# A gated cross-attention block with a mixture of experts: the pieces of one software-pipelined step in another sequence on four engines

## What was changed

Only the sequence of the calls in `pe_step`, `act_step`, `dve_step` and `pool_step` is different. The bodies of the called functions, their semaphore counts and their buffers are as before; the order in which SyncE issues its transfers is too.

```diff
@@ -1220,29 +1220,29 @@
                 if g is not None:
                     tile_pe(eng, g, n, expert)
 
+            if i < N:
+                up_b(eng, i, (0, 1))
             if i - 3 in LISTS:
                 count_pe(eng, i - 3)
             if i >= 3:
                 rank_b(eng, i - 3)
             if i < N:
-                up_b(eng, i, (0, 1))
+                up_b(eng, i, (2, 3))
+            if i + 1 < N:
+                tr1_b(eng, i + 1)
             if g is not None:
                 begin_pe(eng, g, expert)
-            if i < N:
-                up_b(eng, i, (2, 3))
             tile(0)
             tile(1)
             if i - 3 in LISTS:
                 list_pe(eng, i - 3)
             tile(2)
+            tile(3)
             if i < N:
                 down_b(eng, i, (0, 1))
-            tile(3)
+            tile(4)
             if i < N:
                 down_b(eng, i, (2, 3))
-            if i + 1 < N:
-                tr1_b(eng, i + 1)
-            tile(4)
             if 2 <= i < N + 2:
                 tr3_b(eng, i - 2)
             tile(5)
@@ -1258,29 +1258,30 @@
                 if g is not None:
                     tile_act(eng, g, n)
 
+            if i + 1 < N:
+                n1_b(eng, i + 1)
             if i < N:
                 gelu_b(eng, i, (0, 1))
+            if 1 <= i <= N:
+                n2_b(eng, i - 1)
+            if i < N:
+                gelu_b(eng, i, (2, 3))
             if g is not None:
                 begin_act(eng, g)
-            if i < N:
-                gelu_b(eng, i, (2, 3))
             tile(0)
-            if i + 1 < N:
-                n1_b(eng, i + 1)
             tile(1)
-            if 1 <= i <= N:
-                n2_b(eng, i - 1)
-            tile(2)
             if 2 <= i < N + 2:
                 n3_b(eng, i - 2)
+            tile(2)
             tile(3)
-            if i + 1 < N:
-                tr1ev_b(eng, i + 1)
             tile(4)
             if 2 <= i < N + 2:
                 high_b(eng, i - 2)
+            if i + 1 < N:
+                tr1ev_b(eng, i + 1)
+            tile(5)
+            if 2 <= i < N + 2:
                 tr3ev_b(eng, i - 2)
-            tile(5)
             tile(6)
             tile(7)
 
@@ -1291,6 +1292,8 @@
                 if g is not None:
                     tile_dve(eng, g, n)
 
+            if i + 2 < N:
+                xt_add_b(eng, i + 2)
             if i >= 3:
                 slots_b(eng, i - 3)
             if i - 3 in LISTS:
@@ -1298,22 +1301,20 @@
             if g is not None:
                 begin_dve(eng, g)
             tile(0)
-            if i + 2 < N:
-                xt_add_b(eng, i + 2)
             tile(1)
+            tile(2)
             if i - 3 in LISTS:
                 list_ev_dve(eng, i - 3)
+            if 1 <= i <= N:
+                x1_add_b(eng, i - 1)
             if i + 2 < N:
                 xt_stats_b(eng, i + 2)
-            tile(2)
-            if 1 <= i <= N:
-                x1_add_b(eng, i - 1)
             tile(3)
             if 1 <= i <= N:
                 x1_stats_b(eng, i - 1)
+            tile(4)
             if i < N:
                 xt2_add_b(eng, i)
-            tile(4)
             if i < N:
                 xt2_stats_b(eng, i)
             tile(5)
@@ -1322,36 +1323,36 @@
             tile(6)
             if 2 <= i < N + 2:
                 logit_b(eng, i - 2)
+            if 2 <= i < N + 2:
                 choose_b(eng, i - 2)
             tile(7)
 
         def pool_step(eng, i):
             g = tiles_of(i)
+
+            def tile(n):
+                if g is not None:
+                    scatter_c(eng, LISTS[g][0] + n)
 
             def rows(*ns):
                 if i >= 3:
                     scatter_b(eng, i - 3, ns)
 
-            def tile(n):
-                if g is not None:
-                    scatter_c(eng, LISTS[g][0] + n)
-
-            rows(0, 1, 2)
+            rows(0, 1, 2, 3)
             tile(0)
+            rows(4)
+            tile(1)
             if i + 2 < N:
                 norm_factors(eng, i + 2, mv1, rs1, st2.s1, st2.r1, st2.n1)
-            tile(1)
-            rows(3, 4)
+            rows(5, 6, 7)
             tile(2)
+            tile(3)
+            tile(4)
+            tile(5)
+            if i < N:
+                norm_factors(eng, i, mv2, rs2, st2.s2, st2.r2, st2.n2)
             if 1 <= i <= N:
                 norm_factors(eng, i - 1, mv3, rs3, st2.s3, st2.r3, st2.n3)
-            tile(3)
-            rows(5, 6)
-            tile(4)
-            if i < N:
-                norm_factors(eng, i, mv2, rs2, st2.s2, st2.r2, st2.n2)
-            tile(5)
-            rows(7)
             tile(6)
             tile(7)
 
```

## The computation

```python
xt = x_text + y
h = layernorm(xt, g_ffn, b_ffn)
h = jax.nn.gelu(h @ W1 + b1, approximate=False) @ W2 + b2
xt = layernorm(xt + h, g_norm_out, b_norm_out)
...
x = x + jnp.tanh(g_xattn[0]) * xt
...
x_flat = _layernorm(x).reshape(-1, Cc)
logits = jnp.einsum('tc,ec->te', x_flat, router_w)
top_w, top_idx = jax.lax.top_k(softmax(logits), 2)
h = relu(jnp.einsum('tc,efc->tef', x_flat, w1) + b1)
y = jnp.einsum('tef,ecf->tec', h, w2) + b2
x = x + jnp.tanh(g_ffn[0]) * weighted_sum_of_the_two_chosen(y)
```

## Where the time went without the edit

| what | before |
|---|---|
| time, median of 3 | 686.53 us (685.21 to 687.9) |
| the profiled execution: own time, span | 689.71 us, 687.9 us |
| TensorE busy | 462.8 us, 67% of the span |
| VectorE busy | 488.6 us, 71% |
| ScalarE busy | 278.7 us, 41% |
| GpSimd busy | 346.2 us, 50% |
| row scatter to XS (L914) | 64 of 979 ns each |
| result scatter to YP (L1144) | 71 of 974 ns each |

### One profiled run, no edit

The page is one execution under the profiler, slowest core; times in us unless marked ns, Lnnn a source line. Parts: engine busy times, 40 slices in busy tenths (PEclk is TensorE's granted clock), DMA queues, the critical chain, the costliest instruction groups (busy, mean ns, idle before and its releaser), DMA issues.

```text
span 687.9 us, 14472 instructions
## 1 busy us (share of the span) xinstructions
PE 462.8 (67%) x3710; PEld 336.9 (49%) x3710; DVE 488.6 (71%) x2923; ACT 278.7 (41%) x658; POOL 346.2 (50%) x438
## 2 busy tenths in 40 slices
PE   0526275577956877778576766959795767879940
PEld 0424245264553633558354442838484655757730
DVE  7948999999999999512478684756575747535538
ACT  5705264351644533321466552627261534334410
POOL 6997358374473730353322564564555656624420
PEclk9857597875878659775689876989897978989985
DMA  4000053725610000001600002020202122222137
GB/s 132 22 2 14 1 98 67 145 53 91 115 29 7 0 1 0 0 5 32 241 1 0 21 32 55 22 75 24 70 29 67 41 67 71 83 71 56 47 124 264
DMA packets 58742, 39.13 MB, mean 57 GB/s; under 512 B 40185, under 2 KB 52537, under 8 KB 58425
## 3 DMA queue, kind: packets, MB, share of 16 engines
q1 hardware_dynamic: 52912, 28.27, 16.9%
q0 software_dynamic: 4320, 8.92, 3.9%
q10 hardware_dynamic: 1448, 1.19, 0.7%
HBM read 26.22 MB, written 12.14 MB: 56 GB/s over the span
## 4 chain that ended last, share of the span: by engine, by line
DVE 33%; PE 28%; issue 12%; POOL 12%; DMA 8%; ACT 4%; SPq 2%; DVEq 0%; POOLq 0%; ACTq 0%
DVE top L388 8%; DVE Y L392 6%; DVE left_odd L392 5%; PE PS L745 5%; PE PS L767 3%; PE PS L1116 3%; POOL TOEP L1544 3%; DVE X L1153 2%; DMA XS<-XIN 2%; POOL YP L1144 2%; DVE Y L408 2%; PE PS L1099 2%; PE PS L1104 2%; DMA TOEP<-XS 2%; PE PS L1106 2%
## 5 line engine op out<-in xcount | busy, mean ns | idle before, releaser
L1144 POOL DMA_INDIRECT YP<-TOEP x71 | 69.2, 974 | 92.0 <-DVE TOEP L1091 57.5
L1130 DVE SCALAR_TENSOR_TENSOR TOEP<-PS,TOEP 128x512 f16<-128x512 f32 x71 | 49.1, 691 | 80.5 <-ACT TOEP L1126 80.5
L445 PE MATMUL PS<-ident,Y 128*77 128x128 f32 x256 | 45.7, 361 | 51.3 <-POOL Y L434 51.3
L914 POOL DMA_INDIRECT XS<-XIN x64 | 62.7, 979 | 24.8 <-issue 17.7
L445 PEld LDWEIGHTS PS<-ident,Y 128*77 128x77 f32 x256 | 44.2, 212 | 53.4 <-issue 48.4
L1126 ACT ACTIVATE TOEP<-PS 128x512 f16<-128x512 f32 x71 | 42.3, 596 | 54.5 <-PE PS L1106 53.4
L1106 PE MATMUL PS<-TOEP 128*128 128x128 f16 x284 | 61.8, 235 | 0.0
L1104 PE MATMUL PS<-TOEP 128*128 128x128 f16 x284 | 61.4, 235 | 0.0
L1105 PE MATMUL PS<-TOEP 128*128 128x128 f16 x284 | 60.6, 231 | 0.0
L1116 PE MATMUL PS<-TOEP 128*128 x284 | 56.2, 278 | 5.7 <-DVE TOEP L1138 4.6
L392 DVE MATCH_REPLACE8 Y<-top,Y 128x77 f32<-128x77 f32 x256 | 53.9, 220 | 0.0
(11 more groups left out here) (279 smaller groups left out, 1393.3 us busy)
## 6 DMA issues: line engine op xcount, KB each, us to landing
TOEP<-kpad SPq DMA_DIRECT2D x8, 1024.0 KB, 9.3
TOEP<-XS SPq DMA_DIRECT2D x71, 65.0 KB, 1.9
TOEP<-in_E SPq DMA_DIRECT2D x2, 2048.0 KB, 11.2
FO<-YP SPq DMA_DIRECT2D x8, 512.0 KB, 6.6
X<-in_x SPq DMA_DIRECT2D x8, 256.0 KB, 6.5
out<-X SPq DMA_DIRECT2D x8, 256.0 KB, 3.4
YP<-TOEP POOLq DMA_INDIRECT x71, 2.3
XS<-XIN POOLq DMA_INDIRECT x64, 2.4
```

The costliest lines, as they stand in the source:

```text
L445: last = nc.tensor.matmul(PS[0:G, 3, j * T:(j + 1) * T], A[:, h, j, :], ident[:, :], start=h == 0, stop=h == H - 1)
L914: nc.gpsimd.indirect_dma_start(out=XS.ap(), out_offset=bass.IndirectOffsetOnAxis(ap=slots[:, s, n:n + 1], axis=0), in_=xrow[:, s, n % GROU ...
L1130: nc.vector.scalar_tensor_tensor(out=hids_flat[:, j % HS_RING, 1, :], in0=PS[:, 4 + j % 2, :], scalar=0.0, in1=hids_flat[:, j % HS_RING, 0 ...
L1144: nc.gpsimd.indirect_dma_start(out=YP.ap(), out_offset=bass.IndirectOffsetOnAxis(ap=dest[:, j:j + 1], axis=0), in_=ys[:, j % YS_RING, :], ...
```

## On the chip

New time over old: 0.9554, so faster.

The changed kernel took 655.71 us, median of 4 (653.95 to 657.76), against 686.29 us for the kernel before on the same chip: a ratio of 0.9554, 95% interval 0.9517 to 0.959. That is 30.6 us less (0.0446 of 686.29), where 24 had been forecast; the time lies in the range. The profiled execution took 653.95 us, its span is 652.1 us.

What follows compares the result with a forecast made beforehand. No full engine bounds the steps: TensorE waits for loads behind late row scatters, and the MLP's first product waits behind the rank. About 18 plus 6 us off 686.5 gives 663 us, range 645 to 681 at 8 in 10.

Steps and rivals of the forecast that it cites:

- sign: Whole kernel: faster by over 0.5% at 0.86, within 0.5% at 0.06, slower at 0.08.
- this path: Boundaries of steps with tiles: rows behind tile 1 let the next list's loads run ahead, saving about 18 us.
- The second step: Steps without tiles: half the up-projection ahead of the rank hides 2.77 us in two or three steps, about 6 us.
- The warned case: Row scatters together fill four result buffers, holding VectorE and TensorE 4 us in six steps: about 710 us; slower 0.08.

## Review

### Why the prediction was right in sign and total, and where its terms were off

The main cause of the measured outcome is the place of the row scatters on GpSimd. Moving rows 3 to 7 of each group ahead, behind the second tile, and nothing else, took the kernel to 0.9632 of its time; by the ratio that is 25.4 us, where the whole change brought 30.6. The forecast named this path: the eighth row lands late, the next list's loads wait for it, TensorE waits for the loads. The trace before shows TensorE waiting 28.4 us for the loads from 320 us on; with the rows early that wait is gone, and with the whole change 1.5 us are left. With the whole change but the rows late, 16.6 us of it were back and the ratio was 0.9731.

Its size was put too low. The forecast took 18 us of 23.4 us of waiting in steps 5 to 10, on the ground that some of the gap was already filled with MLP work; its own 3 us at seven boundaries would have made 21, and its row left out 5.0 us of the same wait ahead of the last 23 tiles. With the rows early alone, steps 5 to 9 became 22.3 us shorter (in the traces, from the routing matmul of step 4 to that of step 9, 161.9 to 139.6 us) and the whole kernel 25.4. The waits were idle time of TensorE, so what the MLP filled had already been left out of them; nearly all of it came back as time.

The second step said that the first half of the up-projection, put ahead of the rank of the rows, would hide 2.77 us in each of two or three steps without tiles, 6 us in all. This is the step that failed: it misses the place and the size. Undoing the swap in the changed kernel cost 9 us (ratio 0.9684 for 0.9554), and adding it to the early rows gained 12 us (0.9455 for 0.9632). In the traces the only steps without tiles that have rows to rank, 3 and 4, gained 2.1 us by it in the changed kernel and 1.6 in the other: step 3 became 3.8 us shorter in both, and step 4 1.7 and 2.3 us longer. Steps 5 to 7, which have both MLP and tiles and for which the forecast gave it nothing, gained 9.2 and 7.0 us.

There it works in two ways. TensorE had waited, with nothing to do, for VectorE's choice of experts, 1.7 us in steps 6 and 7 and about 3 us in step 5; the up-projection now fills most of that wait. And the up-projection itself became shorter. In steps 5 to 7 of the changed kernel the swap took the wait from 6.4 to 1.1 us and the up-projection's busy time from 15.6 to 11.7 us, which makes the 9.2 us; with the early rows only, 6.1 became 0.6 and 16.1 became 13.5, 8.2 us for the 7.0 gained. The shorter time is the clock's: in step 6 with the early rows alone the half up-projection ran behind that wait at a granted clock of 0.57 (mostly 1.2 GHz) and took 3.38 us; ahead of the wait, straight behind the tiles, the clock is 1.00 (2.4 GHz) and it takes 1.94 us. But the wait does not always cost the clock: one step later in that kernel, behind the same 1.68 us, it was 1.00 and the same matmuls took 1.96 us. Over the four kernels that rank first it fell in four of the eight steps 6 and 7, and no run shows what decides. The Trainium skill, page "TensorE: Matmul & The Clock Gate", section "What's actually happening", states that the clock is throttled by default and that activity releases it; the traces agree in so far as the clock of 0.57 stood behind an idle stretch and 1.00 where work stood in its place, but 1.00 also stood behind half of the idle stretches.

The steps without tiles gained only 1.0 us from the whole change: steps 3 and 4 together gained 5.5 us, but steps 0 to 2 lost 4.6 to a new wait, which the forecast did not count. The new order brings VectorE's two subtractions over 128x4096 values, 4.42 us each, to the same moment as GpSimd's power of 128x4 values, which then takes 5.17 us instead of 1.44. Both long powers stand on the chain of waits: ScalarE's normalisation waits for them, and the second half of the GELUs stands behind that. With these subtractions moved elsewhere steps 0 to 2 took 51.1 us instead of 54.6, and the kernel took 0.9477 of the time before instead of 0.9554, with intervals that just touch. Step 4 gained nothing (18.6 us for 18.0). From 386 to 412 us the chain of waits runs through GpSimd alone, where row scatters of 0.96 us plus 0.3 us of issue now stand ahead of the norm powers; that this costs time was read from the chain and not tried by a run.

The warned case, row scatters in a block that fill the result buffers and give about 710 us, did not come: from 320 us on no wait of VectorE or TensorE for a result scatter is listed in the changed kernel, and steps 8 and 9, with eight scatters of each kind per step, shrank from 57.5 to 45.9 us.

The sum in shares of the time before: early rows 3.7%, up-projection first on top of them 1.8%, all other moves together minus 1.0%, which makes the 4.5% that were measured. That the other moves cost time is shown by the kernel with only the first two (0.9424 to 0.9487, the whole change 0.9517 to 0.959). By the traces the loss lies in steps 0 to 2 (49.8 us with only the two, 54.6 with the whole change) and 5 to 7 (85.9 and 88.4 us). Which of the moves cost how much was separated only for the subtractions. With the early rows alone one of the subtractions also met a power, which took 5.17 us, but there the power is not on the chain of waits.

The total fell within the range because the two gains were both larger than forecast and a loss that was not forecast took some of it back. The second gain was larger for a reason that the forecast did not have, so that part is luck.

### What to carry to other kernels

In a software pipeline, ask of each step which piece the next step's first load waits for, and put that piece as early in its engine's queue as its inputs allow: here one line of GpSimd's order was worth 3.7%. On an engine that takes its pieces in order, put ready work ahead of a piece that waits for another engine; on TensorE this can pay twice, since in half of the cases here the work behind the wait also ran at the lower clock. When pieces of several engines are put in a new order together, look in the trace for pairs that now meet, and try the moves one by one: two of them did better than all.

### What the runs showed of the hardware that was not expected

A wait of 1.7 us on TensorE, between tiles that ran at a granted clock of 1.00, was followed by 3.6 us at 0.57. The up-projection's four matmuls took 3.38 us there and 1.94 us at 1.00. It is not a rule: one step later a wait of the same length was followed by a clock of 1.00, and over four kernels the slow case came in four of eight such steps.

A GpSimd operation on 128x4 values took 5.17 us when it started 0.12 us after a VectorE operation of 4.42 us with two inputs in SBUF. It ended 0.87 us after that operation did (351.13 and 350.26 us), so it looks held until then and run after it. All eight such meetings in the traces of this case took 5.17 or 5.18 us. The Trainium skill, page "SBUF — State Buffer", section "SBUF: two separate sides", says that VectorE and GpSimd share one pair of ports as an exclusive lock, which a VectorE operation with two inputs in SBUF holds for the whole instruction against a GpSimd operation that reads SBUF, if it starts first, so that the other blocks. The trace agrees, with 5.17 us beside the subtraction and 1.44 us when it had been moved away.
